# Final residuals of tiles 7 to 11 one tile later on VectorE, and products that nothing reads on TensorE

## The diff under test

TensorE gets matmuls of the identity with data that lies ready, into a PSUM bank that is free; nothing reads their results. There are 16, 16, 6, 2 and 4 of 128 columns after the transposes of the input tiles 1 to 5, and 10 and 20 of 512 columns before and after the matmul of the index list. On VectorE the residual of tile 8 moves from the pass of tile 9 into that of tile 10, and so on; that of tile 11 goes behind gamma and beta of tile 12.

```diff
+            t.wait_ge(S["t_ve"], NT)
+            pe_warm(t, PS[3][:], yv[:, 0, 0:512], 10)
             t.wait_ge(S["inv_ve"], 1)
             t.matmul(PS[7][:, 256:256 + NCH], T["inv"][:], T["sel"][:], start=True, stop=True).then_inc(S["ix_pe"], 1)
+            pe_warm(t, PS[3][:], yv[:, 0, 0:512], 20)
             t.wait_ge(S["tab_ve"], 1)
             ereg = [t.alloc_register(f"pe_expert{w}") for w in range(NWIN)]
             t.reg_load(ereg, T["ewi"][0:1, 0:NWIN])
-            t.wait_ge(S["t_ve"], NT)
             t.wait_ge(S["sp_act"], 64)
             pe_win_transpose(t, 0)
...
+        def pe_warm(t, out, rhs, n):
+
+            for _ in range(n):
+                t.matmul(out, T["id_bf"][:], rhs, start=True, stop=True)
...
         def pe_start(t):
             for i in range(6):
                 pe_ln_transpose(t, i)
+                if i >= 1:
+                    pe_warm(t, PS[5][:, 0:128], T["id_bf"][:], (16, 16, 6, 2, 4)[i - 1])
...
                 dve_mean(v, t)
                 if t >= 9:
                     dve_affine(v, after, t - 1)
-                dve_residual(v, t - 1)
+                if t != 9:
+                    dve_residual(v, 7 if t == 8 else t - 2)
             dve_bias(v, 13)
             dve_affine(v, after, 12)
+            dve_residual(v, 11)
             dve_bias(v, 14)
             dve_residual(v, 12)
             dve_bias(v, 15)
```

## What the kernel has to compute

```python
# layer part 1: x = x + LN(mamba(LN(x)))
xz = einsum('bld,ed->ble', ln(x), W_in); xs, z = split(xz)
xc = silu(causal_conv4(xs) + conv_b)
a = softplus(einsum(xc @ W_x[:32].T, W_dt) + b_dt)
x = x + ln(((xc * a * silu(z)) @ W_out.T) + ln(x))
# layer part 2: x = x + LN(ffn(LN(x))), one of four experts for each token
t = ln(x)                                   # [tokens, 1024]
e = argmax(t @ W_router)
h = gelu(t @ W1[e] + b1[e])                 # [tokens, 4096]
y = h @ Wo + bo + t
y = (y - mean(y)) * rsqrt(var(y) + 1e-12) * gamma + beta
x = x + ln(y)
```

## Where the time went without the edit

| | us |
|---|---|
| median of 3 runs | 1018.58 |
| lowest and highest | 1014.38, 1095.55 |
| profiled execution, its own time | 1017.17 |
| profiled execution, span of its slowest core (3) | 1015.4 |
| spans of cores 0 to 3 | 1008.4, 1011.5, 1011.5, 1015.4 |
| spans of cores 4 to 7 | 993.8, 996.5, 996.6, 993.5 |

### Its profile

The page is one execution under the profiler, slowest core; times in us unless marked ns, Lnnn a source line. Parts: engine busy times, 40 slices in busy tenths (PEclk is TensorE's granted clock), DMA queues, the critical chain, the costliest instruction groups (busy, mean ns, idle before and its releaser), DMA issues.

```text
span 1015.4 us, 18411 instructions; the slowest of 8 cores (993.5 to 1015.4 us)
## 1 busy us (share of the span) xinstructions
PE 916.4 (90%) x6373; PEld 540.8 (53%) x6373; DVE 643.3 (63%) x1685; ACT 502.3 (49%) x942; POOL 227.7 (22%) x385
## 2 busy tenths in 40 slices
PE   3999999999999999616999999999999999999970
PEld 2444444443445555305888888888884444444430
DVE  6798777777857887833566666666641210477664
ACT  5566545888747762301465555555551000475533
POOL 4432211111032222251111111111114111155320
PEclk9999999999999999856999999999999999999995
DMA  9976556665188568242477677667779959977621
GB/s 226 208 153 117 88 92 94 105 104 94 32 133 181 144 160 162 95 127 70 67 123 122 114 122 124 117 115 126 121 109 227 188 83 165 165 250 237 201 83 62
DMA packets 54100, 134.68 MB, mean 133 GB/s; under 512 B 7988, under 2 KB 16308, under 8 KB 54007
## 3 DMA queue, kind: packets, MB, share of 16 engines
q0 software_dynamic: 41568, 102.37, 54.3%
q1 hardware_dynamic: 12440, 31.14, 11.5%
HBM read 180.50 MB, written 20.99 MB: 198 GB/s over the span
## 4 chain that ended last, share of the span: by engine, by line
PE 68%; DVE 11%; DMA 6%; issue 5%; ACT 4%; another core or an unknown queue 2%; POOL 2%; DVEq 0%; POOLq 0%; ACTq 0%
PE ps L832 24%; PE ps L653 21%; PE ps L608 10%; PE ps L731 7%; DMA x2g<-x_tok,idxc 2%; PE ps L817 2%; DMA y_out<-Y,idxc 2%; DVE st L857 1%; DMA x<-x_loc 1%; DVE st L858 1%; PE ps L721 1%; DMA win<-w_in_t 1%; ACT junk L1381 1%; DVE Y L1052 1%
## 5 line engine op out<-in xcount | busy, mean ns | idle before, releaser
L653 PE MATMUL ps<-lnT,win 128*128 128x512 bf16 (+1 forms) x1152 | 233.2, 357 | 4.5 <-ACT xs L1428 2.5
L1475 ACT ACTIVATE h<-ps,b1w 128x256 f32 (+1 forms) x352 | 157.3, 447 | 159.3 <-PE ps L832 99.7
L653 PEld LDWEIGHTS ps<-lnT,win 128*128 128x128 bf16 x1152 | 100.6, 98 | 126.0 <-issue 13.8
L832 PE MATMUL ps<-xsT,wc 128*128 128x256 bf16 (+1 forms) x1440 | 136.5, 255 | 0.0
L832 PEld LDWEIGHTS ps<-xsT,wc 128*128 128x128 bf16 x1440 | 123.2, 98 | 11.6
L1211 DVE COPY wc<-wq 128x512 bf16 x360 | 99.7, 297 | 34.7 <-PE ps L832 6.5
L1090 DVE SCALAR_TENSOR_TENSOR acc<-xs,conv_w,acc 128x512 f32<-128x512 bf16 x180 | 121.7, 744 | 0.0
L731 PE MATMUL ps<-wout,y 128*128 128x512 bf16 x512 | 117.6, 383 | 0.0
L1381 ACT ACTIVATE junk<-Y,fsc 128x1024 bf16<-128x1024 f32 x32 | 36.6, 1143 | 159.9 <-DVE fsc L1059 137.3
L608 PE MATMUL ps<-wq,h 128*128 128x512 bf16 x512 | 110.7, 379 | 0.0
L832 PE MATMUL ps<-xsT,wd 128*128 128x256 bf16 x720 | 104.9, 272 | 2.1 <-ACT h L1475 0.3
(11 more groups left out here) (184 smaller groups left out, 1118.2 us busy)
## 6 DMA issues: line engine op xcount, KB each, us to landing
wq<-w_t POOLq DMA_DIRECT2D x60, 512.0 KB, 5.4
x<-x_loc SPq DMA_DIRECT2D x32, 512.0 KB, 6.8
win<-w_in_t POOLq DMA_DIRECT2D x64, 256.0 KB, 4.8
x_tok<-x SPq DMA_DIRECT2D x16, 512.5 KB, 12.2
wq<-wo_t POOLq DMA_DIRECT2D x16, 512.0 KB, 5.7
h<-wo_t POOLq DMA_DIRECT2D x7, 1024.0 KB, 18.8
wout<-w_out_t POOLq DMA_DIRECT2D x8, 512.0 KB, 7.4
ln_tok<-ln SPq DMA_DIRECT2D x16, 256.0 KB, 6.1
```

Of the source, the lines that this page charges most:

```text
L653: ins = t.matmul(PS[q % 4][:, 0:n], win[slot][:, 128 * k:128 * (k + 1)], lnT[:, k, c0:c0 + n], start=(k == 0), stop=(k == 7))
L832: ins = t.matmul(ps_slot(s), wc_place(g, s)[:, 128 * k:128 * (k + 1)], xs_slot(s)[:, 4 * kh + k, :], start=(kh == 0 and k == 0 and s < 7), ...
L1475: s.activation(h[:, bass.ds(v + hrow(m), width(w))], ps, AF.Gelu, bias=T["b1w"][:, 32 * w + m:32 * w + m + 1]).then_inc(S["g_act"], 1)
```

## Expected

The prediction took VectorE, not TensorE, to bound the last stage: 4 x 3.54 + 1.2 = 15.4 us leave its chain, nearly all counting at the end, and the products may bring 1 or 2 us. Forecast 1002 us, range 992 to 1009.

## Measured

Faster: a run takes 1.3% less time than it did.

| | before | after |
|---|---|---|
| median, us | 1017.39 | 1003.05 |
| ratio (95% interval) | 1 | 0.987 (0.9825 to 0.9915) |
| profiled execution, its own time, us | 1017.17 | 1000.38 |
| span of its slowest core, us | 1015.4 (core 3) | 998.6 (core 5) |
| spans of cores 0 to 3, us | 1008.4 to 1015.4 | 974.8 to 983.4 |

The kernel is 1.3% faster. The ratio and its interval leave out runs that one die made far longer (before, the one of 1095.55 us), so it is not the quotient of the two medians, which are of four runs each.

The account below looks back on a forecast made before the run.

Parts of the forecast that it names:

- Tile 9's wait: Last stage, VectorE before tile 9's residual: left out of the rows, taken as equal to the others' 3.54 us.
- tile 12's wait: Last stage, VectorE before tile 12's residual: 2.41 us, to shrink by 1.2 us through the residual now ahead of it.
- TensorE would nearly become the bound: End of last stage: VectorE takes tile 15 at 984.8 us, just behind TensorE's last product at 983.3.
- the products' gain: Gather: a higher clock from the unread products may shorten the first transposes and expert products by 1 or 2 us.
- the prediction's reason, that the clock is lost in their longer waits: Gather, slow cores: the products fall asleep again in the longer waits there; no size given.
- At the start: Kernel start: TensorE waits until 31.65 us for a weight load that the unread products don't hasten.
- The feared loss: Gather, slow die: low-clock products outlast their pause by about 3 us, shift transfers some 20 us; end about 1025 us.

Follow-up runs that it names:

- the half dose: Only the residuals of tiles 10 and 11 one tile later, no products, against the kernel before: median 1006.58 us, ratio 0.9913 (0.9898 to 0.9928).

## Afterwards

### Why the prediction was right, and where it was not

**The main cause is the later residuals.** The prediction said that VectorE, not TensorE, sets the end of the last stage, and that each residual of tiles 8 to 11 makes it wait 3.54 us for ScalarE's second variance and scaling of the same tile. Tile 9's wait was taken as equal, and it is: 3.54 us on the slowest core, where the trace names no releaser, and 3.54 or 3.55 us on the seven others, behind ScalarE:

```profile
945.87 1.28 DVE L1052 SCALAR_TENSOR_TENSOR Y<-Y,x2g 128x1024 f32<-128x1024 f32 x1 [3.54 <-issue]
```

One tile later ScalarE's work is done: after the change none of the four waits, on any core. The sum was 4 x 3.54 us, and 1.2 us of tile 12's wait: 15.4 us. Measured from the eviction of tile 9 (VectorE taking it out of PSUM) to tile 13's, VectorE's chain became 15.7 us shorter, 49.8 to 34.2 us on every core. With the later residuals alone and no products the kernel took 0.9851 (0.9831 to 0.9872) of its time before, 15.1 us less. With only the residuals of tiles 10 and 11 later, the same stretch shrank by 8.4 us where 2 x 3.54 + 1.2 = 8.3 was expected, and the kernel took 0.9913 (0.9898 to 0.9928). So nothing but the filled waits is needed to explain the gain, and VectorE's work itself stayed as it was (643.3 us busy before, 642.9 after).

**That TensorE would nearly become the bound held.** The prediction put tile 15's eviction at 984.8 us, 1.5 us behind the end of TensorE's last product. Measured on the slowest core it came at 983.4, 4.9 us behind. On three cores (0, 3 and 4) it came just before that end, by 0.1 to 0.2 us: on core 4 at 976.10, while TensorE's last product, which belongs to the tile's second half, ended at 976.34. VectorE took that half at 976.70 and shows no wait for TensorE there on any core, so the two chains end together, but the limit was not yet felt. Part of the 4.9 us is a wait of 3.6 us before tile 7's residual for gathered rows of x; on the slowest core before the change it was 1.3 us. It varies from core to core (0.5 to 2.5 us before, 0 to 3.6 after), and why was not found. The three cores that have no such wait after the change are 0, 3 and 4; they end VectorE's work 8.0 to 8.2 us behind TensorE's last product, the slowest one 13.1 us behind; before it was 24.3 to 28.6.

**The step that missed is the products' gain.** The prediction allowed 1 or 2 us in the gather from a higher clock. With the products alone, and the residuals where they were, the kernel took 1.0017 (1.0 to 1.0035) of its time before: nothing, or a small loss. Without that term the sum is 1018.58 - 15.4 = 1003.2 us; that 1003.05 was measured, so close by, is luck, as the interval of the ratio alone is 9 us wide. The clock did rise, but on seven of the eight cores it was low again for the first expert products. On core 4 before the change, which has no long waits in this stretch, the granted clock was at half (1.2 GHz) from 436 to 448 us (columns: window, its length, busy us and instructions of PE, PEld, DVE, ACT, POOL, then the granted clock, DMA share and GB/s):

```profile
436.00:440.00 4.00, 0.00 (x0) 0.00 (x0) 1.45 (x8) 0.00 (x0) 2.87 (x3) 0.50 0.32 78
440.00:444.00 4.00, 3.06 (x24) 2.32 (x24) 1.38 (x2) 1.41 (x11) 3.02 (x4) 0.50 0.68 188
444.00:448.00 4.00, 2.49 (x17) 2.04 (x17) 1.38 (x2) 0.00 (x0) 2.85 (x4) 0.50 0.71 214
448.00:452.00 4.00, 4.00 (x45) 3.53 (x44) 1.67 (x3) 1.42 (x3) 3.09 (x4) 0.92 0.82 205
```

On core 0 after, likewise without long waits, it was full (2.4 GHz) from 440 to 448 us and then fell:

```profile
436.00:440.00 4.00, 3.85 (x16) 1.33 (x15) 3.52 (x21) 0.00 (x0) 1.11 (x1) 0.74 0.00 0
440.00:444.00 4.00, 2.86 (x21) 1.39 (x20) 0.73 (x2) 1.17 (x10) 2.88 (x3) 1.00 0.61 156
444.00:448.00 4.00, 1.37 (x21) 1.03 (x20) 1.38 (x2) 0.24 (x3) 3.01 (x4) 1.00 0.72 199
448.00:452.00 4.00, 4.00 (x30) 3.06 (x28) 0.69 (x1) 0.68 (x2) 3.09 (x4) 0.57 0.76 196
```

TensorE's timeline on the same core 0 after shows what it did in between:

```profile
437.21 4.88 PE L642 MATMUL ps<-y,id_bf 128*128 128x512 bf16 x20
442.50 0.61 PE L812 MATMUL ps<-id_bf,xg 128*128 128x128 bf16 x8 [0.41 <-DMA xg<-ln_tok,idxw]
443.84 0.62 PE L812 MATMUL ps<-id_bf,xg 128*128 128x128 bf16 x8 [0.73 <-DMA xg<-ln_tok,idxw]
445.38 0.62 PE L812 MATMUL ps<-id_bf,xg 128*128 128x128 bf16 x8 [0.92 <-DMA xg<-ln_tok,idxw]
447.71 0.62 PE L812 MATMUL ps<-id_bf,xg 128*128 128x128 bf16 x8 [1.71 <-DMA xg<-ln_tok,idxw]
448.17 3.49 PE L826 MATMUL ps<-xsT,wa 128*128 128x256 bf16 x16
```

The 0.57 is the mean of a window that holds both levels. The transposes of a chunk take 0.61 us instead of 1.03, but TensorE then waits for the next gathered chunk, so the time saved is waited. After four such short bursts the clock is low again, and the first 16 expert products take 3.49 us (3.03 to 3.62 on cores 4 to 7 before; 1.9 at the full clock). On one core of the eight, core 3, the waits between the chunks were 0.62 to 0.90 us and the clock stayed up: these products took 1.96 us. From the matmul of the index list to the first matmul of the order row, behind the gather, core 3 took 36.3 us, cores 0 and 2 38.3 and 38.1. So 2 us is an estimate, from one core, of what the clock is worth there; core 1 of the same die took 40.5 us, so the arrival of the chunks moves this stretch as much. With the later residuals and no products one core came to 36.9 us too, with 2.39 us for the 16 products. The Trainium skill (TensorE: Matmul & The Clock Gate, section "Loop structure matters more than you think") says that a long wait for a DMA between the matmuls makes TensorE go cold, to the low clock. Core 0 agrees in direction, though its waits are short: the clock fell behind bursts that waited 0.41 to 1.71 us for a gather.

On the cores of the slower die the prediction's reason, that the clock is lost in their longer waits, fits: on the slowest core after, TensorE waited 4.69 us ahead of the fourth chunk, the granted clock was 0.51 from 448 to 452 us, and the first 16 expert products took 3.34 us. At the start, too, the prediction held: TensorE still waits for a weight load, until 30.51 us on the slowest core after (31.65 before), 29.9 to 31.7 us on the cores of before that show this wait and 30.0 to 31.2 after. The matmul of the index list, ahead of the gather, runs at 434.8 to 438.0 us before and at 435.3 to 437.6 after: nothing was gained up to there.

**The feared loss did not come.** The strongest way to a slower end was that the products, at the low clock, outlast their pause. On the slowest core after, the last 20 ran from 436.89 to 441.83 and the transposes of the first gathered chunk began at 442.40: the pause held them, as on every other core, with 0.15 to 0.79 us to spare. The 20 took 4.94 us, where 8.9 could have been expected (an estimate, twice the 4.47 us of the ten before them), because the granted clock rose while they ran (0.50 from 432 to 436 us, 0.77 in the next 4, then 1.00).

**Open:** the whole change took 0.987 (0.9825 to 0.9915) of the time before, some 13 us less, and the later residuals alone 0.9851 (0.9831 to 0.9872). The intervals overlap, so it is not shown that the products cost anything in the whole change; if they do, no row shows where. VectorE's chain on the slowest core still holds waits that no run tried to fill: 12.1 us before tile 0's residual and 3.6 before tile 7's for gathered rows of x, and 1.9 and 3.5 us for ScalarE in each of tiles 13 and 14.

### What to carry to other kernels

Where an engine works through tiles in a fixed order, look in its timeline for a wait that recurs before the same step of each tile: if another engine's chain on the same tile ends it, put that step one tile later. Here the gain was the wait times the number of tiles, and a part of the wait behind them, for two tiles and for four. It can go no further than the point where the next engine sets the end: here TensorE's last product, which VectorE, taking tile 15, now follows by 5.5 us at most. Check that buffers and gathers that follow this step still come in time. Products that only fill a pause brought nothing here, where the work behind them is paced by gathers; whether they pay where it follows without pauses was not tried.

### What the runs showed that was not expected

In each profiled execution the cores of one die spend some 13 to 20 us more in the gather than those of the other, and it is not always the same one: from the matmul of the index list to the first matmul of the order row it took 52.5 to 57.5 us on cores 0 to 3 before and 37.9 to 38.2 on cores 4 to 7; after the change 36.3 to 40.5 on cores 0 to 3 and 53.4 to 54.2 on cores 4 to 7. With the residuals alone, the products alone and the half dose it was cores 0 to 3 again (52.9 to 56.2). On core 5 after, VectorE has two long waits there (timeline, before its copies of the second and the third transposed chunk):

```profile
450.37 0.69 DVE L976 COPY xsT<-ps 128x1024 bf16<-128x1024 bf16 x1 [6.63 <-remote]
464.98 1.29 DVE L976 COPY xsT<-ps 128x1024 bf16<-128x1024 bf16 x2 [13.92 <-remote]
```

The second chunk's transposes had ended at 444.43 us on this core (443.81 + 0.62), so its data lay ready for 5.9 us. The trace names no engine of the core as the releaser. What VectorE waits for was not found. With and without the change one die ends 16 to 17 us later than the other (medians of the cores' spans), about as much as the change gained.
